# Embedding stage reordered, its poles ahead of the groups and its TensorE a group ahead, and attention's projections as half-width products

### What does this kernel compute?

```python
# embedding: three gathered rows, three projections, one fusion, LayerNorm
item_h = gelu(item_emb @ w_item + b_item)
geo_h = gelu(fourier_feat @ w_geo + b_geo)
visit_h = gelu(visit_feat @ w_visit + b_visit)
cat = jnp.concatenate([item_h, geo_h, visit_h], axis=-1)
fused = _layer_norm(gelu(cat @ w_fuse + b_fuse), ln_gamma, ln_beta)
h = item_emb + RESIDUAL_SCALE * fused * valid_mask
# each of four state-space layers: kernel K from the poles, a long convolution, a gated product
vand = jnp.exp(dtA[:, :, None] * jnp.arange(Lq))
K = 2.0 * jnp.real(jnp.einsum('hn,hnl->hl', Cd, vand))
y = gelu(irfft(rfft(u, n=n) * rfft(K, n=n), n=n)[..., :Lq] + D[:, None] * u)
z = jnp.einsum('oh,bhl->bol', Wout, y) + bout[None, :, None]
# attention, 4 x 2048 tokens, 8 heads of 64
q, k, v = [(x @ W).reshape(b, s, f, h) for W in (Wq, Wk, Wv)]
attn = jax.nn.sigmoid(jnp.einsum('bifh,bjfh->bijh', q, k) * SCALE)
wv = jnp.einsum('bijh,bjfh->bifh', attn, v).reshape(b * s, f * h)
out = jax.nn.relu(wv @ Wo)
```

### What was edited?

The embedding: the first layer's pole powers are made ahead of the groups, quarter by quarter; their decays come from one exponential per pole and seven doubling products on VectorE in place of 32 activations. TensorE projects group g+1 and turns group g+2 before it fuses group g. VectorE's statistics lag five groups instead of two, and the LayerNorm runs in four rounds of 20, 20, 16 and 8 tiles. The state-space weights are loaded inside the embedding's block, and ScalarE's turns for layer 1 are moved to its end. In the state-space stage the first turned powers come ahead of the tap row, and the bias is split after the first states. Attention's y and v projections and the turned output become products with 64 output partitions each, twice as many.

```diff
--- before.py
+++ after.py
...
+    def first_decays(self, act):
+        nc = self.nc
+        act.wait_ge(self.cols_ok, 1)
+        nc.scalar.activation(self.base[:, :], self.cols[:, 1, 0, :], ACT.Exp).then_inc(self.base_ok, 1)
+        nc.scalar.activation(self.rho[:, 0], self.cols[:, 1, 0, :], ACT.Exp, scale=float(P)).then_inc(self.chunk_ok, 1)
+    def multiply_up(self, dve, out):
+        nc = self.nc
+        dve.wait_ge(self.base_ok, 1)
+        nc.vector.tensor_copy(out[:, :, 1], self.base[:, :])
+        dve.drain()
+        done = 1
+        while done < P - 1:
+            more = min(done, P - 1 - done)
+            nc.vector.tensor_tensor(out[:, :, done + 1:done + 1 + more], out[:, :, 1:1 + more], over_last(out[:, :, done], more), ALU.mult)
+            dve.drain()
+            done += more
+    def first_chunk_trigonometry(self, act):
+        nc = self.nc
+        act.wait_ge(self.chunk_in, 1)
+        nc.scalar.activation(self.cosine[:, 0], self.sine[:, 0], ACT.Abs)
+        act.drain()
+        nc.scalar.activation(self.cosine[:, 0], self.cosine[:, 0], ACT.Sin, scale=-TURN, bias=self.quarter[:, :])
+        nc.scalar.activation(self.sine[:, 0], self.sine[:, 0], ACT.Sin, scale=TURN)
+        act.drain()
+    def first_trigonometry(self, act, i):
+        nc = self.nc
+        cos, sin = self.powers[:, 0, self.part(i), 0, :], self.powers[:, 0, self.part(i), 1, :]
+        act.wait_ge(self.reduced, i + 1)
+        nc.scalar.activation(cos, sin, ACT.Abs)
+        act.drain()
+        nc.scalar.activation(cos, cos, ACT.Sin, scale=-TURN, bias=self.quarter[:, :])
+        nc.scalar.activation(sin, sin, ACT.Sin, scale=-TURN).then_inc(self.trig_ok, 1)
+    def first_products(self, dve, i, decay):
+        nc = self.nc
+        dve.wait_ge(self.trig_ok, i + 1)
+        here = self.powers[:, 0, self.part(i), :, 1:]
+        size = decay[:, self.part(i), 1:].unsqueeze(2).broadcast_to([P, self.PER, 2, P - 1])
+        nc.vector.tensor_tensor(here, here, size, ALU.mult).then_inc(self.powers_ok, 1)
...
+        pw.first_decays(act)
         act.wait_ge(made, 2)
+        pw.turns(act, 0, 0)
+        pw.turns(act, 0, 1)
         nc.scalar.activation(slots["cs"], slots["q1"], ACT.Sin, scale=-TURN, bias=quarter[:, :])
         nc.scalar.activation(slots["sn"], slots["r"], ACT.Sin, scale=TURN)
         nc.scalar.activation(slots["sh"], slots["r"], ACT.Sin, scale=TURN / 2)
         act.drain()
         act.nop().then_inc(trig_out, 1)
+        pw.turns(act, 0, 2)
+        pw.turns(act, 0, 3)
...
-    ROUNDS = ((0, 24), (24, 48), (48, 64))
+    ROUNDS = ((0, 20), (20, 40), (40, 56), (56, 64))
...
             poles_rest(sp)
+            own.load(sp, A)
             poles_zeros(sp)
...
+                if g:
+                    pe.wait_ge(feat_sb, g)
...
+                    pe.wait_ge(hid_ok, g)
...
             turn(0)
+            project(0)
+            turn(1)
             for g in range(NG):
-                project(g)
                 if g + 1 < NG:
-                    turn(g + 1)
+                    project(g + 1)
+                if g + 2 < NG:
+                    turn(g + 2)
                 fuse(g)
-                if g == 3:
+                if g == 5:
...
+            def hidden(g):
+                act.wait_ge(proj, g + 1)
+                if g >= 2:
+                    act.wait_ge(fuse_mm, g - 1)
+                nc.scalar.activation(hidT[:, g % 2, :], ps_h[:, :], ACT.Gelu, bias=b_ig[:, :])
+                nc.scalar.activation(hidvT[0:D, g % 2, :], ps_hv[:, :], ACT.Gelu, bias=b_v[:, :]).then_inc(hid_ok, 1)
             poles_scalar(act)
             act.wait_ge(loaded, 16 * (N_LOADS - 1))
             act.wait_ge(zeroed, 5)
             features(0)
+            pw.first_chunk_trigonometry(act)
+            for i in range(pw.QUARTERS):
+                pw.first_trigonometry(act, i)
+            hidden(0)
+            features(1)
             for g in range(NG):
-                act.wait_ge(proj, g + 1)
-                nc.scalar.activation(hidT[:, g % 2, :], ps_h[:, :], ACT.Gelu, bias=b_ig[:, :])
-                nc.scalar.activation(hidvT[0:D, g % 2, :], ps_hv[:, :], ACT.Gelu, bias=b_v[:, :]).then_inc(hid_ok, 1)
                 if g + 1 < NG:
-                    features(g + 1)
+                    hidden(g + 1)
+                if g + 2 < NG:
+                    act.wait_ge(proj, g + 1)
+                    features(g + 2)
                 act.wait_ge(fuse_mm, g + 1)
                 nc.scalar.activation(fused[:, g * GROUP:(g + 1) * GROUP, :], ps_f[g % 2][:, :, :], ACT.Gelu).then_inc(fuse_ok, 1)
-                if g < pw.QUARTERS:
-                    if g == 0:
-                        act.wait_ge(pw.cols_ok, 1)
-                    pw.turns(act, 0, g)
-                if g == 5:
-                    pw.trigonometry(act, 0)
-                    pw.decays(act, 0, decay)
-                if g == 7:
+                if g == 6:
                     embed_root(0)
-                if g == 9:
+                if g == 10:
                     row_root(0)
-                if g == 11:
-                    normalise(0, 0, 12)
+                    embed_root(1)
                 if g == 12:
-                    normalise(0, 12, 12)
-                if g == 14:
-                    embed_root(1)
+                    normalise(0, 0, 20)
             row_root(1)
             embed_root(2)
-            normalise(1, 24, 24)
+            normalise(1, 20, 20)
+            embed_root(3)
             row_root(2)
-            normalise(2, 48, 16)
+            normalise(2, 40, 16)
+            row_root(3)
+            normalise(3, 56, 8)
+            for i in range(pw.QUARTERS):
+                pw.turns(act, 1, i)
...
+            pw.chunk_turns(dve, 0)
+            pw.fractions(dve, 0, 0)
+            pw.fractions(dve, 0, 1)
+            pw.multiply_up(dve, decay)
+            pw.fractions(dve, 0, 2)
+            pw.fractions(dve, 0, 3)
             dve.wait_ge(beta_in, 16)
             nc.vector.tensor_tensor(resid[:, :, :], beta[:, 0, :].unsqueeze(1).broadcast_to([P, TILES, D]), over_last(keep[:, :], D), ALU.mult)
             dve.drain()
+            LAG = 5
+            for g in range(LAG):
+                add_rows(g)
+            other_poles()
+            for i in range(pw.QUARTERS):
+                pw.first_products(dve, i, decay)
             dve.wait_ge(loaded, 16 * (N_LOADS - 1))
-            LAG = 2
-            for g in range(NG):
-                add_rows(g)
-                if g >= LAG:
-                    dve.wait_ge(fuse_ok, g - LAG + 1)
-                    statistics(fused, (g - LAG) * GROUP, (g - LAG + 1) * GROUP)
-                if g == 1:
-                    other_poles()
-                if g == 4:
-                    for i in range(pw.QUARTERS):
-                        pw.fractions(dve, 0, i)
-                    pw.chunk_turns(dve, 0)
-                if g == 7:
+            for g in range(LAG, NG + LAG):
+                if g < NG:
+                    add_rows(g)
+                s = g - LAG
+                dve.wait_ge(fuse_ok, s + 1)
+                statistics(fused, s * GROUP, (s + 1) * GROUP)
+                if s == 3:
+                    last_poles()
+                if s == 4:
                     variance(0, 0, embed_var)
-                    for i in range(pw.QUARTERS):
-                        pw.products(dve, 0, i, decay)
-                if g == 8:
+                if s == 5:
                     embedded(0)
-                if g == 10:
+                if s == 9:
+                    variance(1, 0, embed_var)
                     scales(0)
-                if g == 13:
-                    variance(1, 0, embed_var)
+                    embedded(1)
+                if s == 12:
                     affine(0)
-                if g == 15:
-                    embedded(1)
-            for g in range(NG - LAG, NG):
-                dve.wait_ge(fuse_ok, g + 1)
-                statistics(fused, g * GROUP, (g + 1) * GROUP)
-            variance(2, 0, embed_var)
+                if s == 13:
+                    variance(2, 0, embed_var)
+            variance(3, 0, embed_var)
             scales(1)
             embedded(2)
+            affine(1)
+            embedded(3)
             scales(2)
-            affine(1)
             affine(2)
-
-
-def state_space_layers(nc, m, A, resid, ident, dram_k, pw, hs, u, y):
+            scales(3)
+            affine(3)
...
+    def load(self, sp, A):
+        for k in range(2):
+            for l in range(LAYERS):
+                sp.dma_start(self.w_in[:, l, k, :], A["L0_attn_Wout"][l]).then_inc(self.loaded, 16)
+        sp.dma_start(self.gamma[:, :, :], A["L0_attn_ln_scale"].partition_broadcast(P)).then_inc(self.loaded, 16)
+        sp.dma_start(self.beta[:, :, :], A["L0_attn_ln_bias"].partition_broadcast(P)).then_inc(self.loaded, 16)
```

(114 more changed lines are left out.)

1 line of the change is left out of this document (removed).

### What did one profiled run look like?

One profiled execution on the slowest core, in us unless ns is written; L12 is line 12 of the kernel. 1 busy time (PEld: TensorE's weight loads), 2 busy tenths in 40 slices (PEclk: granted clock), 3 DMA queues, 4 the chain that ended last, 5 costly groups with the idle time before them and its releaser, 6 DMA issues. The chain is left out here.

```text
span 2795.7 us, 38781 instructions
## 1 busy us (share of the span) xinstructions
PE 2375.6 (85%) x16231; PEld 1035.3 (37%) x16231; DVE 835.4 (30%) x1489; ACT 1520.0 (54%) x2120; POOL 102.8 (4%) x113
## 2 busy tenths in 40 slices
PE   5636656568388799999999999999999999999766
PEld 3425555557332433333333333333333333333232
DVE  5376767666635500100100000000001000000265
ACT  5747576663143555555555555555555555555432
POOL 7200000000000000000000000000000000000010
PEclk8557767678679899999999999999999999999888
DMA  4112111111000000000000000000000000000001
GB/s 59 23 42 62 32 31 32 31 32 62 18 1 10 5 1 1 1 1 1 1 1 1 1 1 1 1 1 1 1 1 1 1 1 1 1 1 1 4 0 30
DMA packets 57583, 34.45 MB, mean 12 GB/s; under 512 B 21022, under 2 KB 55558, under 8 KB 57158
## 3 DMA queue, kind: packets, MB, share of 16 engines
q1 hardware_dynamic: 54342, 27.05, 3.6%
q0 software_dynamic: 3072, 4.98, 1.6%
HBM read 27.56 MB, written 4.46 MB: 11 GB/s over the span
## 5 line engine op out<-in xcount | busy, mean ns | idle before, releaser
L1861 ACT ACTIVATE sigmoid_attention_sig<-sigmoid_attention_ps_s 128x1024 f32<-128x1024 f32 x1024 | 965.7, 1030 | 715.9 <-PE sigmoid_attention_ps_s L1811 715.9
L1824 PE MATMUL sigmoid_attention_acc<-sigmoid_attention_sig,sigmoid_attention_v 128*64 128x512 f32 x4096 | 935.3, 598 | 0.0
L1824 PEld LDWEIGHTS sigmoid_attention_acc<-sigmoid_attention_sig,sigmoid_attention_v 128*64 128x64 f32 x4096 | 270.8, 136 | 542.3 <-issue 388.2
L1811 PE MATMUL sigmoid_attention_ps_s<-sigmoid_attention_y_hi,sigmoid_attention_x_hi 64*128 64x512 f16 x2048 | 391.3, 379 | 0.7 <-DVE sigmoid_attention_v L1893 0.7
L1811 PE MATMUL sigmoid_attention_ps_s<-sigmoid_attention_y_lo,sigmoid_attention_x_hi 64*128 64x512 f16 x2048 | 388.6, 376 | 0.0
L1811 PE MATMUL sigmoid_attention_ps_s<-sigmoid_attention_y_hi,sigmoid_attention_x_lo 64*128 64x512 f16 x2048 | 388.5, 376 | 0.0
L1870 DVE TENSOR_SCALAR sigmoid_attention_y_hi<-sigmoid_attention_ps_p 128x512 f16<-128x512 f32 x64 | 44.3, 692 | 835.1 <-PE sigmoid_attention_ps_p L1776 835.1
L1811 PEld LDWEIGHTS sigmoid_attention_ps_s<-sigmoid_attention_y_hi,sigmoid_attention_x_hi 64*128 64x128 f16 x2048 | 99.0, 93 | 349.7 <-issue 206.9
L1877 DVE TENSOR_SCALAR sigmoid_attention_v<-sigmoid_attention_ps_p 128x512 f32<-128x512 f32 x48 | 33.2, 692 | 500.7 <-PE sigmoid_attention_ps_p L1789 500.7
L1811 PEld LDWEIGHTS sigmoid_attention_ps_s<-sigmoid_attention_y_hi,sigmoid_attention_x_lo 64*128 64x128 f16 x2048 | 99.8, 94 | 121.1
L1811 PEld LDWEIGHTS sigmoid_attention_ps_s<-sigmoid_attention_y_lo,sigmoid_attention_x_hi 64*128 64x128 f16 x2048 | 100.3, 95 | 60.6
(11 more groups left out here) (419 smaller groups left out, 2386.4 us busy)
## 6 DMA issues: line engine op xcount, KB each, us to landing
state_space_layers_toep<-kernel_rows SPq DMA_DIRECT2D x32, 512.0 KB, 4.4
parked_resid<-all_resid SPq DMA_DIRECT2D x1, 2048.0 KB, 6.6
streams_u<-parked_resid SPq DMA_DIRECT2D x1, 2048.0 KB, 7.8
out_h<-end_turned SPq DMA_DIRECT2D x8, 256.0 KB, 3.1
embed_tokens_rows<-in_rows,embed_tokens_index POOLq DMA_INDIRECT x64, 3.7
state_space_layers_w_in<-in_L_attn_Wout SPq DMA_DIRECT2D x8, 32.0 KB, 3.8
tate_space_layers_b_left<-in_L_attn_bout SPq DMA_DIRECT2D x1, 256.0 KB, 5.5
kernel_rows<-state_space_layers_krow SPq DMA_DIRECT2D x16, 7.9 KB, 1.4
```

The lines of the kernel that those rows point to most:

```text
L1811: last = nc.tensor.matmul(ps_s[u % SLOTS][:, h, :], xs[rows, t * P:(t + 1) * P], ys[rows, n % 2, :], start=part == 0, stop=part == 2)
L1824: last = nc.tensor.matmul(acc[h * D:(h + 1) * D, :], v[:, b % 2, j, 2 * hp + h, :], sig[:, u % RING, h, :], start=j == 0 and hp == 0, stop ...
L1861: nc.scalar.activation(sig[:, u % RING, :, :], ps_s[u % SLOTS][:, :, :], ACT.Sigmoid, scale=SCALE / (X_UP * Y_UP)).then_inc(sig_ok, 1)
```

### What were the times without the change?

| what | value |
|---|---|
| time, median of 3 runs | 2794.67 us (2792.02 to 2795.16) |
| profiled execution, its time and its span | 2797.47 us, span 2795.7 us |
| PE / ACT / DVE / POOL busy in the span | 2375.6 / 1520.0 / 835.4 / 102.8 us |
| 13 to 186 us (embedding): PE, ACT, DVE busy; granted clock | 95.86, 112.94, 95.19 us; 0.68 |
| 186 to 224.4 us (start of the state-space stage): PE, ACT, DVE busy; granted clock | 13.71, 14.00, 20.71 us; 0.68 |
| 1500 to 2600 us (inside attention): PE, ACT, DVE busy; granted clock | 1100.00, 632.31, 88.68 us; 1.00 |

### Faster or slower?

Run time went down by 1.7%.

| | before | after |
|---|---|---|
| time, median of 4 runs | 2793.35 us (2788.33 to 2795.16) | 2743.86 us (2742.11 to 2747.01) |
| span of the profiled execution | 2795.7 us | 2740.4 us |
| ratio after to before | | 0.9825, 95% interval 0.9813 to 0.9837 |

The kernel is 49.5 us faster by the medians. The two profiled executions differ by 55.3 us, and they show where. All marks are starts in the two timelines. The last affine's end is its start plus its duration, and the next stage begins with its first instruction on TensorE, VectorE or ScalarE.

A forecast was written before the change was run, and what follows sets the result against it. The prediction saw no engine as the embedding's limit, only TensorE-ScalarE round trips and pole work, and TensorE busy throughout attention. Gains of 28 + 18 + 8 = 54 us took 2794.67 to 2741 us, range 2714 to 2766.

The forecast's parts named there:

- 46 us ahead of attention and 8 in it: Whole kernel: gains of 28 us in the embedding and 18 at the next stage's start, then 8 in attention.
- The groups of the embedding, 28 us earlier at the last fused gelu: Embedding: poles first without decays, first gelus near 45 us, 5.5 us a group, last fused gelu about 133 instead of 160.71.
- The LayerNorm tail keeps its length: End of the embedding: the LayerNorm tail behind the last fused gelu stays as long as before, no gain or loss.
- The turns go under the tail: Embedding's end: 9.44 us of ScalarE turns and TensorE's weight wait move from the next stage's start under the LayerNorm tail.
- The scan 22 us earlier behind the barrier: State-space stage's start: VectorE's scan, at 225.48 us before, comes 22 us earlier after the barrier.
- The 4 us given back between two states: State-space stage: bias splitting and chunk turns between two VectorE states give back about 4 us, leaving 18 of 22.
- Attention, 8 us: Attention: half-width y and v projections gain 10 us, turned outputs cost about 2, leaving 8 us.
- the first half of this term: Attention's projections: the last step falls from 0.31 to about 0.22 us, 0.09 for each of 64 y and 48 v, 10 us.
- the second: Attention's turned outputs: with twice the products they cost about 2 us.
- The strongest rival: Attention's halves not side by side: 48 us lost, embedding gains nothing, 18 gained, 2825 us; slower by over 0.2% had 0.04.

### Why the total came close and most of its terms did not

The kernel became 49.5 us faster by the medians (2793.35 to 2743.86 us), against a forecast of 54 us and a time of 2741. The direction, the time and the range held. The main cause is a shorter front (all that runs ahead of attention) and a shorter attention: in the two traces attention begins 31.1 us earlier, and it lasts 24.0 us less. Taken from the medians, what is left for the front is 49.5 - 24.0 = 25.5 us. With attention's change alone, in a kernel otherwise as before, attention also lasted 24.0 us less. The forecast had split the gain otherwise, as 46 us ahead of attention and 8 in it. Its two errors by the traces, 15 us too much and 16 too little, cancelled, and that the total came so close was luck.

- **The groups of the embedding, 28 us earlier at the last fused gelu: the mechanism was right, measured 32.** The forecast said that no engine is the limit, that the poles come first without 9.44 us of decays, and that a group then takes 5.5 us, from 45 to 133 us. The trace has 40.77 to 128.76 us, 88.0 us for 16 groups, which is 5.5 each, so the 4 us beyond the forecast are the earlier start. The 5.5 is a mean of unlike stretches: from the first fused gelu (49.00 us) to the eleventh (90.82) a group took 4.2 us, the next one took 13.75, and the four behind it 6.0 each. That one group shows the gathers that the forecast named: VectorE waited 4.38 us for gathered rows until 98.64, and ScalarE 7.57 us until 100.59 for the statistics that stand behind them. Where the groups ran fastest, from 83 to 91 us, the view has TensorE busy for all of the 8 us, so there it had become the limit.
- **Two experiments on the same stretch.** Taking TensorE's lookahead out cost 8.6 us at the last fused gelu and 9.8 us in the time. A group in the loop then took 4.38 us instead of 3.77 where the clock was full, and TensorE's 462 products were busy for 82.09 us at a mean granted clock of 0.73 instead of 68.93 at 0.83. Making the decays on ScalarE again, at the poles' new place, moved the last fused gelu by 9.4 us in its trace; the medians rose by only 4.3 us, and two of the four executions were as fast as the changed kernel, so what the shorter decays are worth in the time stays open.
- **"The LayerNorm tail keeps its length": this step failed.** From the last fused gelu to the end of VectorE's last affine it grew from 28.6 to 38.3 us. VectorE's new order left it idle twice for ScalarE's normalisation, 5.46 and 2.82 us, because the scales that release ScalarE stood behind an affine and the next round's rows; in the kernel before, the last scales stood ahead of the last two affines. With the scales put earlier, in a kernel whose layer-1 turns were already moved behind the barrier, both waits vanished and the first scan came 6.9 us earlier; the median was 6.4 us lower, with overlapping intervals. The tail still lasted 31.6 us, and the last 3.0 us of its growth were not traced to one cause.
- **"The turns go under the tail": this step failed too.** They need the same engine as the normalisation, so they could only start when it ended. They ran from 164.33 to 173.76 us with VectorE done at 167.09, and held the barrier. With the turns moved behind the barrier, into ScalarE's idle time, the first scan came 6.4 us earlier and the median was 5.3 us lower, although the intervals of the two ratios overlap. The tail and the turns together gave back 16.3 us of the 32.
- **The scan 22 us earlier behind the barrier: this term was too large, measured 15.6.** The waits for weights, now loaded from 14.44 us on, and for 9.44 us of turns are gone as forecast. What the sum left out is the chain up to TensorE's state products: GpSimd's memsets (174.03 to 178.43 us) beside VectorE's copies (175.59 to 178.47), then a tap row of 5.75 us and the turned powers, ahead of the first state products at 189.03 us. VectorE waited 6.60 us for them.
- **The 4 us given back between two states: they did not last.** The second scan of layer 0 gained 24.6 us where the first had gained 31.2, but the third gained 28.8 and the last scan of layer 3 31.5 (670.4 to 638.9). VectorE's new work fell mostly into its wait for ScalarE's work on the next layer's powers, which shrank from 12.54 to 8.34 us.
- **Attention, 8 us: the first half of this term was nearly right, the second had the wrong sign.** Attention's projections became half-width products, with a stationary side of 64 columns in place of 128 and twice as many. The forecast took 0.09 us from each of 112 projections, as only the step behind one would shrink. That step fell from 0.31 to 0.21 us, and together with the products behind it a group with a projection fell from 4.43 to 4.30 us. With the projections alone changed, attention lasted 15.1 us less, against 10 forecast. The turned outputs were to cost 2 us for having twice the products. They gained 8.9: sixteen half-width products with their loads took 0.52 us, where eight full-width ones took 1.04.
- **The turned outputs are bound by loading, not by multiplying.** Before, the eight stationary loads of one turned output occupied 0.97 of the 1.04 us; after, sixteen loads of half the columns occupied 0.55 us. Both forms stream 64 columns past each stationary side, so only the loaded width differs. A single load took 138 ns with 64 columns and 192 ns with 128, and two halves ran side by side. Part of the gain is the step to the next product, which has 64 output columns: the last full-width product started 0.21 us ahead of it, against 0.12 us from one of the eight to the next, so that an estimated 0.1 of the 0.52 us is the change of shape that falls away. The Trainium skill, page "TensorEngine Tiling (Array Packing)", section "Key Properties", says that different tiles can execute weight loads and matmuls in parallel, and these two traces agree.
- **The strongest rival did not come.** It was that the halves do not run side by side, at 0.43 us more for each projection. The four half-width products of a projection take 0.45 us up to the next product, where the two full-width ones took 0.53.

The 55.3 us between the two profiled executions are more than the 49.5 us between the medians. With attention's change alone the front, unchanged, ended 6.4 us earlier than in the kernel before, and the embedding's last fused gelu came 2.7 us earlier (158.0 to 160.7), so single traces of this front are to be read to about that much. Attention's own length was 1668.8 us in each of the three traces compared for it (the changed kernel, attention's change alone, and the one without the lookahead). How much of the front's gain the poles' new place alone is worth was not isolated, nor was the longer lag of VectorE's statistics.

### What carries over to other kernels?

When work is moved "under" another engine's tail, list what the engine that gets it still has to do there: a tail bound by VectorE had no room on ScalarE, since ScalarE's last normalisation was its last step too. When rounds are made smaller, the instruction that releases the other engine should be issued ahead of one's own bulk work; here two rounds each added a wait. For small products with a wide stationary side, look at how long the loads take and not only at the columns streamed or the number of instructions: two halves of the array loaded side by side halved the time of an output that twice the instructions seemed to make dearer. And check a sum by its terms in the trace even where its total is right.

### What did the runs show of the hardware?

- A step between two products of unlike array shape costs about 0.1 us. From a score product (64 rows by 128 columns) to a full or a half-width one it is 0.31 us, from a full-width projection to a half-width product also 0.31, but 0.21 to 0.24 us between products of one shape. The Trainium skill, page "TensorEngine Tiling (Array Packing)", section "Key Properties", says that changing the tiling mode drains the engine; these steps agree with it.
- Sixteen f32 loads of 64 columns took 0.55 us in all, eight of 128 columns 0.97 us, at a granted clock of 1.00.
- In the changed kernel's groups up to 106 us the granted clock fell to 0.50 twice. The first time it was at 0.50 from 79 to 81 us, after TensorE had sat idle for 1.97 us up to 77.78. The second time it was at 0.53 from 95 to 97 us, while TensorE was busy for the whole 2 us, after 1.64 us without work for want of gathered rows up to 93.43; the longer idle time, 7.48 us up to 104.60, came only after that fall, and the clock stayed at 0.50 through it.
- The granted clock in the view did not always tell the pace. It reads 1.00 from 40.8 to 73 us in the changed kernel, yet the first f32 projections there, at 43.16 us, took 1.11 us each, and those from 48.90 us on 0.64. Without the lookahead the same projections took 1.11 us at a granted clock of 0.50 (45.69 us).
